# Pairwise bilinear products: plain fp32 matmuls in two 64-row tiles in place of split operands, with two output buffers

## The edit

The fp32r split goes away: no high and low parts, no `x_split`, no `w_split`. W is laid out by the host on 128 partitions, the pairs of even fields on rows 0 to 63 and those of odd fields on rows 64 to 127. One transpose now makes both fields of a couple (2k, 2k+1), 12 a tile in place of 46. Each product is one plain fp32 matmul over 64 rows per bank, and the matmuls of the even and the odd field of a couple alternate, in two different PSUM slots. There are two output buffers, and each leaves in two stores (first and last tile: five). x is loaded for two tiles at once, so that a partition holds two neighbouring batch rows. Weights are loaded in four parts straight to where the matmuls read them.

```diff
+    KS = F // 2
...
+    W_START = [sum(F - 1 - 2 * m for m in range(k)) for k in range(KS + 1)]
...
+    def pieces(i):
         partners = F - 1 - i
-        n = -(-partners // SLOT_PAIRS)
-        cut = [partners * c // n for c in range(n + 1)]
-        products += [(i, a, b - a) for a, b in zip(cut, cut[1:])]
+        return [(i, a, min(SLOT_PAIRS, partners - a)) for a in range(0, partners, SLOT_PAIRS)]
+
+
+    def couples(k):
+        even, odd = pieces(2 * k), pieces(2 * k + 1)
+        return [(even[n] if n < len(even) else None, odd[n] if n < len(odd) else None)
+                for n in range(max(len(even), len(odd)))]
+
+    products = [piece for k in range(KS) for couple in couples(k) for piece in couple if piece]
...
+    GROUPS = [(0, 6), (6, KS)]
+    AHEAD_AFTER = 5
+    OWN_AFTER = 0
...
+    CHUNKS = [(0, 3), (3, KS)]
+    FINE = [[(0, 1), (1, 2), (2, 3)], [(3, 5), (5, KS)]]
...
+    W_PARTS = [(0, 1), (1, 2), (2, 4), (4, KS)]
+
+    x_pairs = x.rearrange("(t p r) f e -> t p (r f e)", p=P, r=2)
+    out_tiles = out.rearrange("(t p r) q e -> t r p (q e)", p=P, r=2)
...
-        w_split = sb("w_split", [P, PAIRS * E], fp32r)
-        x_sb = [sb(f"x_sb{n}", [P, F * E]) for n in range(X_BUFFERS)]
-        x_split = sb("x_split", [P, FIELDS, 3, E], fp32r)
-        xt_sb = sb("xt_sb", [P, FIELDS, 2, P], fp32r)
-        out_sb = sb("out_sb", [P, PAIRS * E])
+        w_sb = sb("w_sb", [P, W_START[KS] * E])
+        x_sb = [sb(f"x_sb{n}", [P, 2, F * E]) for n in range(2)]
+        xt_sb = sb("xt_sb", [P, KS, P])
+        out_sb = [sb(f"out_sb{n}", [P, PAIRS * E]) for n in range(2)]
...
+            def store(c, s, left):
                 tile = number(c, s)
-                for n, (i0, i1) in enumerate(CHUNKS):
-
-                    sp.wait_ge(scaled, tile * PRODUCTS + chunk_end[n])
-                    cols = pair_cols(i0, i1)
-                    sp.dma_start(out_tiles[tile, :, cols], out_sb[:, cols]).then_inc(stored[n], 16)
+                first, last = s == 0, left == 0
+                for n, chunk in enumerate(CHUNKS):
+                    for k0, k1 in FINE[n] if first or last else [chunk]:
+                        sp.wait_ge(scaled, tile * PRODUCTS + end_of(k1))
+                        cols = pair_cols(k0, k1)
+                        sp.dma_start(out_tiles[2 * c + s // 2, s % 2, :, cols],
+                                     out_sb[s % 2][:, cols]).then_inc(stored[s % 2][n], 16)
...
-            def x_high(c, s, i0, i1):
-                act.wait_ge(x_loaded[s % X_BUFFERS], 16 * loads(c, s))
-                nc.scalar.copy(x_split[:, i0:i1, 0:3:2, :],
-                               x_sb[s % X_BUFFERS][:, i0 * E:i1 * E].rearrange("p (i o e) -> p i o e", o=1, e=E)
-                               .to_broadcast([P, i1 - i0, 2, E])).then_inc(x_high_ready, 1)
...
+                    act.dma_start(x_sb[0][:, 0], x_pairs[0, :, 0:F * E]).then_inc(x_first, 16)
+                    act.dma_start(x_sb[0][:, 1], x_pairs[0, :, F * E:2 * F * E]).then_inc(x_loaded[0], 16)
+                    act.dma_start(x_sb[1][:].rearrange("p r e -> p (r e)"), x_pairs[1]).then_inc(x_loaded[1], 16)
+                elif s % 2 == 0 and left >= 2:
+
+                    act.wait_ge(scaled, tile * PRODUCTS)
+                    act.dma_start(x_sb[(s // 2 + 1) % 2][:].rearrange("p r e -> p (r e)"),
+                                  x_pairs[2 * c + s // 2 + 1]).then_inc(x_loaded[(s // 2 + 1) % 2], 16)
+                for kind, n, ahead, slot, _ in plan(first, last):
+                    if kind == "group":
+                        evacuate(tile + ahead, n, slot)
...
-            def x_low(s, i0, i1):
-                nc.gpsimd.tensor_tensor(x_split[:, i0:i1, 1, :],
-                                        x_sb[s % X_BUFFERS][:, i0 * E:i1 * E].rearrange("p (i e) -> p i e", e=E),
-                                        x_split[:, i0:i1, 0, :], ALU.subtract).then_inc(x_split_ready, 1)
...
+            def transposes(s, g, slot):
+                k0, k1 = GROUPS[g]
+                for k in range(k0, k1):
+                    at = (k - k0) * P
+                    done = nc.tensor.transpose(slots[slot][:, at:at + P],
+                                               x_of(s)[:, 2 * k * E:(2 * k + 2) * E], identity[:])
                 done.then_inc(transposes_ready, 1)
 
-            def product(n, slot):
-                i, j0, jn = products[n]
-                for v in range(2):
-                    for a in range(0, jn, BANK_PAIRS):
-                        b = min(a + BANK_PAIRS, jn)
-                        q = FIRST_PAIR[i] + j0
-                        done = nc.tensor.matmul(slots[slot][:, a * E:b * E], xt_sb[:, i, v, :],
-                                                w_split[:, (q + a) * E:(q + b) * E], start=(v == 0), stop=(v == 1))
-                done.then_inc(product_ready, 1)
-
-            def tile_program(c, s, first, left):
+            def bank(piece, slot, b):
+                i, j0, jn = piece
+                rows = slice(E * (i % 2), E * (i % 2) + E)
+                a, z = b * BANK_PAIRS, min((b + 1) * BANK_PAIRS, jn)
+                q = W_START[i // 2] + j0
+                done = nc.tensor.matmul(slots[slot][:, a * E:z * E], xt_sb[rows, i // 2, :],
+                                        w_sb[rows, (q + a) * E:(q + z) * E], start=True, stop=True)
+                if z == jn:
+                    done.then_inc(odd_ready if i % 2 else even_ready, 1)
+
+            def couple_products(couple):
+                for b in range(SLOT_BANKS):
+                    for piece, slot in couple:
+                        if b * BANK_PAIRS < piece[2]:
+                            bank(piece, slot, b)
...
+                for k in range(KS):
+                    for g, (k0, _) in enumerate(GROUPS):
+                        if k == k0:
+                            pe.wait_ge(xt_ready, tile * len(GROUPS) + g + 1)
+                    if first and k in [k0 for k0, _ in W_PARTS]:
+                        pe.wait_ge(w_loaded[[k0 for k0, _ in W_PARTS].index(k)], 16)
+                    for couple in couples(k):
+                        numbers = [products.index(piece) for piece in couple if piece]
+                        for n in numbers:
+                            slot_free(tile, before_of[n])
+                        couple_products([(products[n], slot_of[n]) for n in numbers])
+                    if k == OWN_AFTER:
+                        group(1, 0)
+                    if k == AHEAD_AFTER and not last:
+                        pe.wait_ge(x_loaded[(s + 1) // 2 % 2], x_loads(c, s + 1))
+                        group(0, 1)
...
+                        earlier = c * 2 + s // 2 + extra
+                        dve.wait_ge(stored[s % 2][chunk], earlier * 16)
+                    if n in EVEN:
+                        dve.wait_ge(even_ready, tile * len(EVEN) + EVEN.index(n) + 1)
+                    else:
+                        dve.wait_ge(odd_ready, tile * len(ODD) + ODD.index(n) + 1)
                     o = (FIRST_PAIR[i] + j0) * E
                     xj = (i + 1 + j0) * E
-                    nc.vector.tensor_tensor(out_sb[:, o:o + jn * E], slots[slot][:, 0:jn * E],
-                                            x_tile[:, xj:xj + jn * E], ALU.mult).then_inc(scaled, 1)
+                    nc.vector.tensor_tensor(out_sb[s % 2][:, o:o + jn * E], slots[slot_of[n]][:, 0:jn * E],
+                                            x_of(s)[:, xj:xj + jn * E], ALU.mult).then_inc(scaled, 1)
...
-    w = np.ascontiguousarray(np.transpose(L0_rec_W, (1, 0, 2)))
     B, F, E = x.shape
+    weights = np.transpose(L0_rec_W, (1, 0, 2))
+    first = [i * (2 * F - i - 1) // 2 for i in range(F + 1)]
+    even = [weights[:, first[i]:first[i + 1]] for i in range(0, F, 2)]
+    odd = [np.pad(weights[:, first[i]:first[i + 1]], ((0, 0), (0, 1), (0, 0))) for i in range(1, F, 2)]
+    w = np.ascontiguousarray(np.concatenate([np.concatenate(even, 1), np.concatenate(odd, 1)], 0))
+    w = w.reshape(2 * E, -1)
```

More of the change, by code:

```diff
@@ L42, in pairwise_bilinear @@
-    PRODUCTS = len(products)
[L46 to L52, removed]
-    def uses_of(first, last):
[L56 to L62, removed]
+    FIRST_PAIR = [i * (2 * F - i - 1) // 2 for i in range(F)]
@@ new lines, in pairwise_bilinear @@
+    PRODUCTS = len(products)
+    EVEN = [n for n, piece in enumerate(products) if piece[0] % 2 == 0]
+    ODD = [n for n, piece in enumerate(products) if piece[0] % 2 == 1]
+    GROUPS = [(0, 6), (6, KS)]
+    AHEAD_AFTER = 5
+    OWN_AFTER = 0
+    def uses_of(first, last):
+        uses = [("group", 0, 0)] if first else []
+        for k in range(KS):
+            uses += [("product", n, 0) for n, piece in enumerate(products) if piece[0] // 2 == k]
+            if k == OWN_AFTER:
+                uses.append(("group", 1, 0))
+            if k == AHEAD_AFTER and not last:
+                uses.append(("group", 0, 1))
@@ L71, in plan @@
         uses = uses_of(first, last)
```

(152 more changed lines are left out.)

56 lines of the change are left out of this document (19 added, 37 removed).

## The program it belongs to

```python
# x: (4096, 24, 64) fp32, W: (276, 64, 64) fp32, out: (4096, 276, 64) fp32
i_idx, j_idx = _pair_idx(x.shape[1])      # all pairs i < j of the 24 fields
xi = x[:, i_idx, :]
xj = x[:, j_idx, :]
return jnp.einsum('bpe,pef->bpf', xi, W) * xj
```

## Baseline

| | |
|---|---|
| time, median of 3 runs | 811.64 us (810.85 to 811.93) |
| profiled execution, span | 810.4 us |
| TensorE matmul (PE) busy | 763.9 us (94%), 4736 instructions |
| VectorE (DVE) busy | 684.6 us (84%), 968 instructions |
| ScalarE (ACT) busy | 280.5 us (35%) |
| GpSimd (POOL) busy | 135.3 us (17%) |
| HBM read, written | 29.69 MB, 289.41 MB, mean 394 GB/s |
| chain that ended last | PE 84%, ACT 8%, DVE 3%, POOL 2% |

### One profiled run, no edit

One profiled execution on the slowest core, in us unless ns is written; L12 is line 12 of the kernel. 1 busy time (PEld: TensorE's weight loads), 2 busy tenths in 40 slices (PEclk: granted clock), 3 DMA queues, 4 the chain that ended last, 5 costly groups with the idle time before them and its releaser, 6 DMA issues.

```text
span 810.4 us, 14250 instructions
## 1 busy us (share of the span) xinstructions
PE 763.9 (94%) x4736; PEld 666.7 (82%) x4736; DVE 684.6 (84%) x968; ACT 280.5 (35%) x231; POOL 135.3 (17%) x44
## 2 busy tenths in 40 slices
PE   4779999999999999999999999999999999999995
PEld 3668888888888888888888888888888888888883
DVE  6859888889888888988888988888988888898886
ACT  3543333432333442333443333343233344233320
POOL 5561111101111101111100111110111110111100
PEclk9999999999999999999999999999999999999998
DMA  9979999999999999999999999999999999998888
GB/s 210 295 294 406 409 405 408 409 415 413 408 407 408 405 404 421 408 408 406 407 402 420 413 403 411 403 409 411 415 407 406 409 403 406 420 409 372 365 367 366
DMA packets 42207, 319.32 MB, mean 394 GB/s; under 512 B 4752, under 2 KB 4752, under 8 KB 21456
## 3 DMA queue, kind: packets, MB, share of 16 engines
q1 hardware_dynamic: 37584, 293.95, 89.8%
q10 hardware_dynamic: 4608, 25.17, 8.2%
HBM read 29.69 MB, written 289.41 MB: 394 GB/s over the span
## 4 chain that ended last, share of the span: by engine, by line
PE 84%; ACT 8%; DVE 3%; POOL 2%; issue 1%; DMA 1%; ACTq 0%; DVEq 0%
PE slot L296 63%; PE slot L285 21%; ACT xt_sb L195 8%; POOL w_split L254 2%; DVE out_sb L365 1%; DVE w_split L339 1%; DMA out_sb<-w_dram 1%; DVE w_split L342 1%; POOL x_split L242 0%; ACT w_split L189 0%; ACTq L178 0%; DVEq L96 0%
## 5 line engine op out<-in xcount | busy, mean ns | idle before, releaser
L365 DVE TENSOR_TENSOR out_sb<-slot,x_sb 128x640 f32<-128x640 f32 (+9 forms) x960 | 666.1, 763 | 110.1 <-PE slot L296 108.2
L296 PE MATMUL slot<-w_split,xt_sb 128*128 128x512 f32 (+7 forms) x3264 | 635.4, 346 | 11.6 <-DVE out_sb L365 3.2
L296 PEld LDWEIGHTS slot<-w_split,xt_sb 128*128 128x128 f32 x3264 | 507.2, 191 | 90.3 <-DVE out_sb L365 15.8
L195 ACT CAST xt_sb<-slot 128x1024 fp32r<-128x1024 f32 x192 | 187.8, 979 | 494.7 <-PE slot L285 494.7
L285 PE MATMUL slot<-identity,x_split 128*128 128x128 f32 x1472 | 198.9, 278 | 26.6 <-ACT xt_sb L195 15.8
L242 POOL TENSOR_TENSOR x_split<-x_sb,x_split 128x1472 fp32r<-128x1472 f32 (+2 forms) x33 | 109.3, 3313 | 616.2 <-ACT x_split L182 616.2
L285 PEld LDWEIGHTS slot<-identity,x_split 128*128 128x128 f32 x1472 | 166.9, 142 | 45.0 <-ACT xt_sb L195 19.3
L182 ACT CAST x_split<-x_sb 128x2944 fp32r<-128x2944 f32 (+2 forms) x33 | 85.3, 2586 | 3.5 <-DMA x_sb<-x_dram 3.5
L254 POOL TENSOR_TENSOR w_split<-out_sb,w_split 64x2624 fp32r<-64x2624 f32 (+4 forms) x5 | 25.2, 5056 | 11.7 <-ACT w_split L189 11.6
L339 DVE CAST w_split<-out_sb 64x1472 fp32r<-64x1472 f32 (+3 forms) x4 | 10.6, 2643 | 7.8 <-DMA out_sb<-w_dram 7.8
L189 ACT CAST w_split<-out_sb 64x2624 fp32r<-64x2624 f32 (+4 forms) x5 | 9.7, 1956 | 2.3 <-DMA out_sb<-w_dram 2.3
## 6 DMA issues: line engine op xcount, KB each, us to landing
out_dram<-out_sb SPq DMA_DIRECT2D x32, 1440.0 KB, 5.4
out_dram<-out_sb SPq DMA_DIRECT2D x32, 1312.0 KB, 5.6
out_dram<-out_sb SPq DMA_DIRECT2D x32, 1184.0 KB, 5.8
out_dram<-out_sb SPq DMA_DIRECT2D x32, 1152.0 KB, 5.0
out_dram<-out_sb SPq DMA_DIRECT2D x32, 1056.0 KB, 6.1
out_dram<-out_sb SPq DMA_DIRECT2D x32, 960.0 KB, 6.1
out_dram<-out_sb SPq DMA_DIRECT2D x32, 928.0 KB, 6.4
out_dram<-out_sb SPq DMA_DIRECT2D x32, 800.0 KB, 6.7
```

The costliest lines, as they stand in the source:

```text
L195: nc.scalar.copy(xt_sb[:, i0:i1].rearrange("p i v b -> p (i v b)"), slots[slot][:, 0:(i1 - i0) * 2 * P]).then_inc(xt_ready, 1)
L296: done = nc.tensor.matmul(slots[slot][:, a * E:b * E], xt_sb[:, i, v, :], w_split[:, (q + a) * E:(q + b) * E], start=(v == 0), stop=(v == 1))
L365: nc.vector.tensor_tensor(out_sb[:, o:o + jn * E], slots[slot][:, 0:jn * E], x_tile[:, xj:xj + jn * E], ALU.mult).then_inc(scaled, 1)
```

## Forecast, written ahead of the run

The prediction took DMA to bound the changed kernel at 23.3 us a tile: 747 us for 32 tiles, plus 14 us start and 4 us end, sum 765 us. It predicted 766 us, range 748 to 797.

## Timing with the edit

The kernel now needs 25.2% more time.

The changed kernel took 1016.12 us (median; 1014.51 to 1019.26), the kernel before 811.36 us in the same comparison: a ratio of 1.2525 (95% interval 1.2503 to 1.2548). It is 25% slower.

A forecast was written before the change was run, and what follows sets the result against it.

The forecast's parts named there:

- what then bounds is DMA: Steady state: with PE below VectorE's 20.9 us, DMA sets the tile time, 9.04 MB out and 0.79 MB in, 23.3 us.
- the sum: Whole kernel: 747 us for 32 tiles, 14 us before the first store and 4 us for the end, 765 us.
- Overlap of the row tiles: PE: even and odd matmuls run at the same time, so only 9,216 columns a tile pass one after another.
- The price of a plain fp32 column: PE matmuls: a column may cost 2.1 ns, beside 1.3 us of transposes, before PE passes VectorE's 20.9 us.
- VectorE's work unchanged: VectorE: its work per tile stays as in the kernel before, 20.9 us.
- DMA at 420 GB/s or more: Stores: two output buffers and fewer, larger stores keep DMA near 420 to 421 GB/s, so 23.3 us a tile.
- The start: Before the first store: without weight splits it leaves at an estimated 14 us in place of 26.7.
- the end: After the 32 tiles: 4 us estimated.
- The strongest way to slower: PE: row tiles do not overlap, a plain column costs 1.7 ns; 31.3 us a tile, about 1,020 us; slower overall 0.11.

## Afterwards

### Why the prediction was wrong

The prediction was 766 us (748 to 797); measured were 1016.12.

**The main cause.** The changed kernel issues the products of an even and an odd field as a couple, which takes two of the four PSUM slots at once. It also cuts a field's partners into 16 and the rest. The next large couple can start only when VectorE has emptied both slots of the last one, it takes 2.0 us, and VectorE has only the small couple (1.2 us or less) to do meanwhile. So PE and VectorE wait for each other in turn: VectorE waited 335.7 us for PE where it had waited 108.2. With equal pieces alone put back, the kernel took 786.91 us in place of 1016.12. With 16-partner pieces coupled with small ones it took 867.80 us, although PE had 2.1 us more to do in a tile. With eight one-bank slots in place of four two-bank ones, and so pieces of 8 and the rest, it took 775.09 us. That the loss comes from large couples alternating with small ones is shown by the first two. The part of the slots is shown less cleanly, since the third made the pieces smaller too. In the kernel before, where each product takes one slot, the unequal cut cost only 18.5 us.

**The step that failed** is the sentence that what then bounds is DMA. It compared the engines' busy times per tile (PE below VectorE's 20.9 us, DMA 23.3 us) and took the largest as the time of a tile. That holds only if the buffers between the engines keep both at work. The slots were in the diff, with the waits for both ahead of each couple, and no term of the sum stood for them. The tile averaged 31.1 us in place of the predicted 23.3; it took 28.6 us at full clock with PE busy for 19.8 and VectorE for 20.9 of them.

**A second term came with the first.** The granted clock fell to 0.88 on average. From 524.5 to 533.3 us it was 0.61, a mix of the two levels (1.2 and 2.4 GHz; weight loads took 0.33 us there from 525.7 on, and 0.19 before), behind 5.5 us in which PE was busy for 2.6 (the first three numbers of a row are the window, its length and PE's busy time, the last three the granted clock, the DMA share and GB/s):

```profile
519.00:524.50 5.50, 2.60 (x14) 1.37 (x16) 4.16 (x7) 0.00 (x0) 0.00 (x0) 1.00 1.04 449
524.50:533.30 8.80, 7.80 (x26) 3.90 (x23) 4.21 (x6) 0.00 (x0) 0.00 (x0) 0.61 1.05 452
```

That cost 2.4 us a tile, about 78 of the 225 us lost in the steady state. The clock was 0.99 in the two four-slot kernels with less waiting (786.91 and 867.80 us), with nothing done for it directly. It was not tried whether the kernel would take 28.6 us in every tile if the clock alone were held up.

**Overlap of the row tiles: right.** The prediction counted the even fields' columns alone. In the changed kernel two matmul records, one of each row tile, start every 0.43 us at full clock. With both fields' products in one row group, and at the same lower clock level, a step of 0.85 us served one record in place of two; that kernel took 2056.94 us, at the lower level throughout.

**The price of a plain fp32 column: bound right.** The allowance was 2.1 ns before PE passes VectorE. Each matmul of 512 columns is two records of 0.43 us each, 0.86 us or 1.7 ns a column. The Trainium skill (FP8 and Floating Point Precision, TensorE Precision Notes) gives true fp32 four passes. Four times 512 columns at 2.4 GHz is 0.85 us, an estimate from that page's figure; the trace agrees.

**VectorE's work unchanged: right** (20.95 us a tile against 20.86).

**DMA at 420 GB/s or more: right as a rate, once the slots let it; not shown as what bounds.** 23.3 us a tile were predicted; the eight-slot kernel had 23.1, at 420 to 430 GB/s, where the kernel before had shown full DMA engines at 407 to 411. So that reading of 1.00 was no ceiling. But the 23.1 are an average of tiles of 21.3 us, in which VectorE was busy throughout, and of a pause of VectorE of 5.5 to 5.9 us in each round of four tiles; for stores it waited 8.7 us in the whole run. That the average meets the predicted 23.3 is in part chance. Which of two buffers, larger stores and paired loads gave the rate was not separated.

**The start roughly right, the end too short.** The first store leaves at 17.1 us, 3 us later than estimated, in place of 26.7. For the end 4 us were estimated; the span went on for about 9 us after VectorE's last product in the changed kernel, and for 30 us in the eight-slot kernel, whose large stores took 30 us from issue to landing (14.4 and 11.7 us in the changed kernel). There 32 tiles of 23.1 us leave 35 us for start and end together, twice the 18 of the sum.

**The strongest way to slower had the right time by another mechanism.** Row tiles that do not overlap were to make PE work 31.3 us in each tile and the kernel take 1,020 us, and 1,016 were measured. The match is chance: they overlap, and PE was idle for 29% of the span. A total that fits a rival does not show the rival; the idle time of each engine tells them apart.

### What to carry to other kernels

Where one engine fills PSUM and another empties it, the time of a round is not the larger of two busy times. Walk one round of the slot ring: from the moment when the slots that a step needs are free, to when its result can be read, and ask whether the reader has that much work left in the other slots. If steps are grouped so that they take several slots at once and finish together, make the groups equal in the reader's work, or make the slots more and the pieces smaller. When PE begins to wait in each round its clock may fall too: here that added 2.4 us a tile to the 4.6 of the waiting.

### What the hardware showed unexpectedly

- A kernel whose PE was busy 99% of the time with 64-row fp32 matmuls all in one row group stayed at the lower clock level (1.2 GHz) for its 2,055 us (a single run): six transposes took 1.54 us halfway through, against 0.88 in the changed kernel. With the same number of matmuls in two row tiles the clock rose about 4 us after they began (weight loads of 0.34 us until 12.59 us, 0.21 at 13.44, the first matmul at 9.86).
- DMA engines that read as fully busy moved 407 to 411 GB/s in the kernel before, and 428 with two output buffers and stores of 3.9 and 4.9 MB in the eight-slot kernel, by the same reading of 1.00. The busy share of the DMA engines did not tell how much room was left.
- In the eight-slot kernel VectorE stood still for 5.5 to 5.9 us at six turns of the program's loop, with no releaser in the profile (around one of them, from 415 to 425 us, the DMA engines were busy for 0.91 of the time or more). In the other kernels VectorE has no wait without a releaser. The cause is open.
